# Fewer filler matmuls ahead of the first projection, two small loads moved to another queue, one GpSimd rounding step moved into the scan

### Which function is being tuned?

```python
def reference(x, ctx, g_xattn, g_ffn, ...):            # x (4,256,256), ctx (4,256,128)
    x = x + tanh(g_xattn[0]) * scan_layer(ctx, layernorm(x))
    x = x + tanh(g_ffn[0]) * quantized_ffn(layernorm(x))   # weights rounded to float8_e4m3
    x = x + tanh(g_xattn[1]) * attention(layernorm(x), ctx)
    x = x + tanh(g_ffn[1]) * experts(layernorm(x))         # 8 experts, top 2, and a shared one
    return x

def scan_layer(ctx, z):
    x = einsum('bld,ed->bel', ctx, in_proj_w)              # the first projection, 128 -> 256
    x = silu(causal_conv4(x) + conv_b)                     # u
    dt_low, Bm, Cm = split(einsum('bdl,ed->bel', x, x_proj_w), [8, 24], axis=1)
    dt = softplus(dt_proj_w @ dt_low + dt_proj_b)
    A = -exp(A_log)                                        # (256, 16)
    for t in range(256):                                   # state is (b, 256, 16)
        state = state * exp(dt[t] * A) + (dt[t] * x[t]) * Bm[t]
        y[t] = sum_n(state * Cm[t])
    return swapaxes((y + D * x) * silu(z), 1, 2)
```

### What was edited?

The first group of fillers goes from five of 256 columns and one of 128 to two of 256 and two of 128; the second group, four of 128 columns ahead of the dt product, is left out. `small` (136 KB) and `keys` (192 KB) leave ScalarE's queue for SyncE's, `small` right behind `start`, `keys` behind `xz`; `dtw` is now the only load that ScalarE issues. The exponential that makes `negA` moves behind the softplus terms on ScalarE. The third rounding step of piece 0 moves on GpSimd from ahead of the diagonals to between two products of the scan.

```diff
-            for name, dst, src in (("start", st_in[:, :], start), gate_up(0), ("wkv", wkv[:, :], w_kv), ("wkvd", wkvd[:, :], w_kvd), ("xz", xzs[:, :, :], xz),
-                                   ("cons", con[:, :], cons), ("wq", wqT[:, :, :], w_q), gate_up(1)):
+            for name, dst, src in (("start", st_in[:, :], start), ("small", cst[:, :], small_c), gate_up(0), ("xz", xzs[:, :, :], xz),
+                                   ("keys", kin[:, :, :], keysT), ("wkv", wkv[:, :], w_kv), ("wkvd", wkvd[:, :], w_kvd), ("cons", con[:, :], cons), ("wq", wqT[:, :, :], w_q), gate_up(1)):
                 load(name, dst, src)
@@ gpsimd
                     g.tensor_scalar(sp_m[:, e, :], sp_x[:, e, :], SMALL, None, ALU.is_gt).then_inc(sem["sp_mask"], 1)
-                rounding_step(0, 2)
                 for i in range(3):
                     diagonals(i)
@@ gpsimd
             def pieces():
+                yield T["scan"] + T["d"] * 9.2 + 1
+                rounding_step(0, 2)
                 yield T["scan"] + T["d"] * 12.2 + 1
                 rounding_step(6, 0)
@@ scalar
-                for name, dst, src in (("small", cst[:, :], small_c), ("dtw", dtws[:, :], dtw), ("keys", kin[:, :, :], keysT)):
-                    a.dma_start(dst, src).then_inc(came[name], 16)
+                a.dma_start(dtws[:, :], dtw).then_inc(came["dtw"], 16)
@@ scalar
                 a.preload_act_table_set("natural_log_exp_and_others")
-                al = vec[:, V_AL:V_AL + 2 * NS].rearrange("p (a n) -> p a n", a=2)
-                a.activation(negA[:, :, :], al, ACT.Exp).then_inc(sem["act_const"], 1)
                 softplus_terms(0)
                 a.wait_ge(sem["c_ps"], 1)
                 a.activation(c_row[:, :], ps[0:NS, CPB, L - OWN:L], ACT.Copy).then_inc(sem["c_row"], 1)
                 u_copy(1)
                 softplus_terms(1)
+                al = vec[:, V_AL:V_AL + 2 * NS].rearrange("p (a n) -> p a n", a=2)
+                a.activation(negA[:, :, :], al, ACT.Exp).then_inc(sem["act_const"], 1)
@@ tensor
                 pe.wait_ge(sem["zero"], 1)
-                keep_up(7, 5, D)
-                keep_up(7, 1)
+                keep_up(7, 2, D)
+                keep_up(7, 2)
                 loaded(pe, "start")
@@ tensor
                     pe.matmul(ps[:, DTP[e], 0:L], ident, vec[:, V_DTB + e:V_DTB + e + 1].to_broadcast([P, L]), start=True, stop=False)
-                keep_up(7, 4)
                 pe.wait_ge(sem["setup"], 1)
```

### What does the profiler show before the change?

The page is one execution under the profiler, slowest core; times in us unless marked ns, Lnnn a source line. Parts: engine busy times, 40 slices in busy tenths (PEclk is TensorE's granted clock), DMA queues, the critical chain, the costliest instruction groups (busy, mean ns, idle before and its releaser), DMA issues.

```text
span 99.3 us, 1952 instructions; the slowest of 8 cores (98.8 to 99.5 us)
## 1 busy us (share of the span) xinstructions
PE 91.2 (92%) x722; PEld 75.8 (76%) x722; DVE 58.6 (59%) x119; ACT 60.6 (61%) x147; POOL 50.8 (51%) x68
## 2 busy tenths in 40 slices
PE   5999998899999999789999899867999999999980
PEld 4777776688988997578999899556998656777860
DVE  1008489999997999499942604792295584302110
ACT  0517998999999999659854337016856424415400
POOL 7100799998999859899999770810000200000000
PEclk9999999999999999999999999999999999999999
DMA  2979922699999999960000000000000000000001
GB/s 49 301 194 316 307 107 73 212 342 276 310 327 313 330 330 322 364 226 12 0 0 0 7 0 0 0 0 7 0 7 0 0 0 0 0 0 0 0 0 53
DMA packets 2936, 11.87 MB, mean 119 GB/s; under 512 B 344, under 2 KB 872, under 8 KB 2544
## 3 DMA queue, kind: packets, MB, share of 16 engines
q1 hardware_dynamic: 2624, 11.41, 36.4%
q10 hardware_dynamic: 304, 0.35, 1.1%
HBM read 11.62 MB, written 0.14 MB: 118 GB/s over the span
## 4 chain that ended last, share of the span: by engine, by line
PE 66%; POOL 17%; DVE 6%; issue 5%; ACT 3%; DVEq 0%; POOLq 0%
PE ps L1203 12%; PE ps L1191 6%; POOL diag L418 6%; PE ps L1044 6%; PE ps L925 5%; PE ps L1035 4%; PE ps L1137 4%; PE ps L1016 4%; POOL pb L375 4%; PE ps L1062 3%; PE ps L1125 2%; DVE mxf L822 2%; PE ps L1144 2%; POOL sp_m L364 2%; PE ps L1094 2%
## 5 line engine op out<-in xcount | busy, mean ns | idle before, releaser
L768 DVE TENSOR_TENSOR_SCAN hb<-dA,ps 128x512 f32<-128x512 f32 x15 | 17.5, 1208 | 1.2 <-PE ps L1016 0.6
L1016 PEld LDWEIGHTS ps<-diag,duT 128*128 128x128 f32 x96 | 12.2, 192 | 1.6 <-ACT duT L609 0.7
L605 ACT ACTIVATE dA<-dt_sb,negA 128x255 f32<-128x255 f32 x30 | 13.1, 500 | 0.2 <-DVE hb L768 0.2
L1203 PE MATMUL ps<-w13s,bT 128*128 128x352 f32 (+1 forms) x40 | 13.0, 465 | 0.0
L1016 PE MATMUL ps<-diag,duT 128*128 128x128 f32 x96 | 12.4, 276 | 0.5 <-ACT duT L609 0.5
L375 POOL TENSOR_TENSOR pb<-hb,csb 128x256 f32<-128x256 f32 x15 | 10.7, 734 | 1.5 <-DVE hb L768 1.4
L1203 PEld LDWEIGHTS ps<-w13s,bT 128*128 128x128 f32 x40 | 7.2, 190 | 3.6 <-DVE xmean L899 0.5
L339 POOL TENSOR_SCALAR mags<-mags 128x512 f32<-128x512 f32 x4 | 6.0, 1488 | 7.6 <-ACT mags L638 7.6
L1035 PE MATMUL ps<-pb,cst 128*128 128x256 f32 x32 | 9.4, 387 | 0.0
L589 ACT ACTIVATE raw_gu<-ps,r 128x176 f32<-128x176 f32 x10 | 4.1, 407 | 7.9 <-PE ps L1203 7.9
L876 DVE SCALAR_TENSOR_TENSOR csb<-ps,rt,raw_gu 128x176 f32<-128x176 f32 x8 | 3.1, 398 | 7.3 <-ACT raw_gu L589 7.3
(11 more groups left out here) (232 smaller groups left out, 200.3 us busy)
## 6 DMA issues: line engine op xcount, KB each, us to landing
w13s<-in_w SPq DMA_DIRECT2D x2, 1764.0 KB, 18.5
w2s<-in_w SPq DMA_DIRECT2D x1, 1792.0 KB, 25.1
raw_gu<-in_w_gu SPq DMA_DIRECT2D x3, 512.0 KB, 9.1
raw_dn<-in_w_dn SPq DMA_DIRECT2D x1, 768.0 KB, 10.7
csb<-c_rows SPq DMA_DIRECT2D x1, 704.0 KB, 7.6
wo<-in_w_o SPq DMA_DIRECT2D x1, 512.0 KB, 11.6
con<-in_cons SPq DMA_DIRECT2D x1, 406.0 KB, 9.2
csb<-c_rows SPq DMA_DIRECT2D x1, 320.0 KB, 5.7
```

Of the source, the lines that this page charges most:

```text
L605: a.activation(dA[:, n % 3, e, 1:L], dt_sb[:, e, 1:L], ACT.Exp, scale=negA[:, e, n:n + 1]).then_inc(sem["dA"], 1)
L768: v.tensor_tensor_scan(flat(hb[:, n % 3]), flat(dA[:, n % 3]), ps[:, input_bank(n), :], 0.0, ALU.mult, ALU.add).then_inc(sem["h"], 1)
L1016: mm = pe.matmul(to, duT[:, t, e * P:e * P + P], diag[:, t, DIAG.index(n), :], start=True, stop=True)
L1203: mm = pe.matmul(ps[:, GB[g % NG], 0:w], bT[:, k, :], w13s[:, k, o:o + w], start=(k == 0), stop=(k == K2 - 1))
```

### How fast was the old version?

| quantity | value |
|---|---|
| median of 3 runs | 102.69 us (101.63 to 103.36) |
| profiled execution, its own time | 101.39 us |
| span of its slowest core (3) | 99.5 us |
| PE busy | 91.4 us, 92% |
| VectorE, ScalarE, GpSimd busy | 58.6, 60.7, 50.8 us |
| TensorE busy from 21.5 to 32 us, of 10.50 | 10.25 us |
| GpSimd busy in the same stretch | 10.10 us |
| TensorE busy from 32 to 42 us, of 10.00 | 9.90 us |
| GpSimd and VectorE busy in the same stretch | 8.18, 8.53 us |
| bytes moved from 10 to 12.5 us, and from 12.5 to 15 us | 309 and 93 GB/s |

### What happened to the run time?

The kernel now needs 1.2% more time.

The changed kernel took 103.36 us (median of 21 runs, 101.96 to 107.0) against 101.7 us before (21 runs); the ratio to before is 1.0121, 95% interval 1.009 to 1.0152. It became 1.2% slower. The forecast was 101.2 us. The medians take in all runs and the ratios only the fast ones of each kernel (within 1.5% of its fastest, with both dies alike; 11 of the 21 runs of the changed kernel), so the ratio is smaller here than the quotient of the medians.

A forecast was written before the change was run, and what follows sets the result against it. The prediction took the opening's serial chain, from first projection through the C rows' DRAM trip to GpSimd's first product, as the bound, with TensorE full behind it: 102.69 minus about 1.5 gives 101.2 us, 8 times in 10 between 100.2 and 102.3.

The forecast's parts named there:

- The projection starts about 2.3 us earlier: Opening on TensorE: with four fillers left, they end near 3.8 us instead of 6.24, so the first projection starts 2.3 us earlier.
- the forecast's 1.5 us: Whole kernel: the gain from the earlier opening, about 1.5 us, carried through the scan to the end.
- The wc product, which ran while the speed rose, will now run wholly at the lower speed; its end near 7.35 us: Opening on TensorE: wc product wholly at the lower speed, ending near 7.35 us instead of 8.7.
- The C rows were to come 1.7 us earlier: Opening chain: second silu about 1.5 us earlier; with the 0.23 us exponential out, C rows about 1.7 us earlier.
- The rival: TensorE in the opening: lower speed through dt and C products takes 3 to 4 us more, about 104.5 us; chance 0.06.
- The write of the C rows may wait and win slightly less: 1.6 us: C rows' trip through DRAM: queue carries weights until about 13.2 us, write ready near 12.4 may wait; gain 1.6 us.
- The rounding step in the scan costs about nothing: Scan on GpSimd: the moved rounding, 1.26 us, costs about nothing, as GpSimd is ahead after 32 us and TensorE sets the pace.
- The sum: Whole kernel: 102.69 us minus about 1.5 gives 101.2 us.

### Why was the prediction wrong?

The main cause of the measured outcome is the cut of the fillers, and the step of the prediction that failed is TensorE's clock. The prediction let the clock rise at the same time as before, on every core; with few fillers it rose at times between about 4 and 13.4 us, different from core to core, and the kernel's time is that of the slowest core. Cutting the first group of fillers alone, in the kernel before, cost 3.0% (1.7 to 4.3%) and left four of eight cores at the lower clock until 13 to 14 us, at 101.6 to 103.8 us, while the other four took 97.2 to 99.3; putting both groups back into the changed kernel, with all its other edits, brought it to 0.9989 of the kernel before (0.9933 to 1.0045) and the cores to 98.3 to 99.9 us on average. The late rise is not the whole loss: a second term, the late C rows, is told below.

The steps of the prediction, one by one; core numbers are those of the profile of the changed kernel, where nothing else is said.

- "The projection starts about 2.3 us earlier." Nearly right: it started at 3.90 to 4.57 us against 6.03 us on seven of eight cores before. But the prediction took it that the first load, `start`, had long been there. That held on the core it read (3.87 us); over the eight cores before it came between 3.87 and 6.23 us. That the projection could start early on all cores is owed to the new queues: with few fillers and the old queues one core got `start` only at 6.0 us. On three of eight cores the gain arrived: they took 97.0 to 97.3 us, about 2 us under the 98.8 to 99.5 us of before and more than the forecast's 1.5 us. Part of that is luck: spreading the C rows took 3.7 to 3.9 us on them against 4.6 to 6.0 us before, and the prediction had no such gain.

- "The wc product, which ran while the speed rose, will now run wholly at the lower speed; its end near 7.35 us." This step failed, and both ways. The wc product multiplies two small weight matrices for dt, on 8 of TensorE's 128 rows. The reading beneath it was already wrong: four overlapping records of the projection take 2.07 us at the lower speed and 1.03 us at the higher (with the fillers back), so 1.65 us shows the rise within the projection, and the wc product of before, 1.12 us, ran wholly at the higher. In the changed kernel the clock rose before the wc product on six cores, which ended it at 6.15 to 6.88 us. On cores 1 and 3 it rose near 13.4 us, and the projection, the wc product, the bias product and the dt products took 2.07, 2.07, 2.08 and 3.62 us (dt before: 1.89); the wc product ended there at 8.0 to 8.1 us. The C rows were to come 1.7 us earlier: on the six they were copied at 11.7 to 12.6 us against 13.5 to 14.1 before, on the two late cores at about 14.5. Those two cores took 99.8 us, 2.8 us more than core 0. The Trainium skill, TensorE: Matmul & The Clock Gate, section Part 1: The HAM clock gate, says that one kernel shows different numbers of slow matmuls from run to run; the traces agree, here from core to core within one execution. The same passage puts the penalty of the ramp at under 1% of a typical kernel; here it is 2.8 of 99.8 us, 2.8%, and the measurement decides.

- The rival, "with fewer fillers TensorE stays at the lower speed through the dt and C products, about 104.5 us", is what happened, but only on some cores (two of eight in the profile), and it was given 0.06. That was the misjudged chance. The fillers had looked like pure delay; with them the clock rose early on every core. How they do it is shown only in part: TensorE was busy without a gap on the late cores too. With the 128-row bias product put ahead of the 8-row wc product all eight cores rose before 8 us in both profiles taken with this order; with the wc product first and few fillers, two to four of eight didn't, in the profiles of four kernels. So what runs behind the fillers matters, not only that something runs. That it is the number of rows, and not something else in the order, is argued and not shown.

- "The write of the C rows may wait and win slightly less: 1.6 us." Right in kind, too small in size. The write took 2.2 to 3.1 us instead of 1.39 on five cores, and spreading the rows took 5.4 us on two of the early cores and 3.7 to 4.1 on the others. On core 6, whose clock rose early, the rows were there at 20.9 us, against 18.3 on core 0, and it ended at 99.7 us against 97.0. With the second load of weights (512 KB) moved behind the C rows the write took 1.4 to 1.7 us everywhere, yet the ratio moved only from 1.0121 to 1.0067 (0.9986 to 1.0148). The Trainium skill, DMA: Bandwidth & Descriptors, section Queues, rings and completion order, says that each DMA engine takes its descriptors in ring order; that the write is shorter when these weights are queued behind it agrees.

- Not in the prediction at all: ScalarE takes the magnitudes of the first weights ahead of the second silu. Before, it came to them at 9.4 to 10.0 us without a wait. Now it comes there up to 2 us earlier, and the weights, behind `small` in the queue, are not always there: it stood 0.64, 1.25 and 1.06 us on cores 2, 4 and 6. A faster opening ran into a transfer that had had slack.

- "The rounding step in the scan costs about nothing." Borne out: on core 0 TensorE took 22.5 us from its first product of the scan to the end of the scan (16.91 to 39.44), on the kernel before's core 3 23.0 us (18.86 to 41.91), and from there both need 57.6 us to their ends. With the fillers back and this step still in the scan the ratio was 0.9989.

- The sum was made for one core. The chain of one core gave a fair gain for that core, but with eight cores the time follows the spread: mean core 99.0 before and 99.2 after, slowest 99.8 and 100.9 us. In the profile the two late cores ended at 99.8 us, hardly above the 99.5 of the slowest core before; what went beyond was core 4 at 101.0 us, an early core with late C rows and a second fall of the clock: granted clock 0.51 from 62.9 to 66.3 us, where its second set of score products took 2.06 us instead of 1.15. Such falls are about as frequent before as after (the mean clock was under 0.99 on 38 of 184 cores of the runs behind the ratios before and on 20 of 88 after), so they don't explain the difference. Among the cores without one, 12 of 68 took over 100 us after and none of 146 before. Which of these rose late isn't recorded, as only one run of each kernel was traced; in the trace with the weights moved behind the C rows a core that rose late and had no second fall took 101.5 us.

How the loss divides between the late clock and the late C rows is not shown. With the 128-row product first, so that no core rose late, the ratio was still 1.0103 (1.004 to 1.0166); but this order also delays the wc copy, so it is no clean removal. With both delays taken out at once (128-row product first, weights behind the C rows) the slowest core fell from 100.9 to 99.6 us and the ratio to before from 1.0121 to 0.9953 (0.9881 to 1.0025). So the two together account for the loss; taking them out doesn't give back the whole gain of the best core. What keeps it is seen in part: the wc copy comes later in this order, and three of eight cores fell to a granted clock of 0.51 to 0.52 from 10.7 to 14.1 us after a wait of 0.69 us. Why spreading the C rows takes 3.6 to 4.1 us on some cores and mostly over 5 on others stayed open.

### What carries over to other kernels?

Filler matmuls ahead of the first real product can be worth more than the time that they block: cut them only after looking at the durations of the first products on every core, not on one. They can also cover a load that comes at different times on different cores. Where the time is that of the slowest of eight cores, a change that makes three cores 2 us faster and leaves others where they were, or behind, is no gain. And when an opening is pulled forward, list the transfers that had slack in it: each may be the next wait.

### What did the runs show of the hardware that was not expected?

- TensorE can be busy and stay at the lower clock: with few fillers it worked without a gap from 1.18 to beyond 9.9 us (core 4 of the kernel before with only the first group of fillers cut) and stayed at 1.2 GHz, while in the kernel before it was at 2.4 GHz by 7.9 us on all eight cores.
- The clock can be lost again within the opening: after an 8-row product and a wait of 0.69 us the granted clock was 0.51 to 0.52 from 10.7 to 14.1 us (three of eight cores with the 128-row product first and the weights behind the C rows).
- Two small loads (136 and 192 KB) in a second queue go with a late first transfer in the first queue: in the three kernels that had them there ScalarE began on `start` (288 KB) between 3.8 and 6.2 us, and each had one core at 6.0 us or later; in the five kernels that had them behind it in its own queue it began between 3.5 and 4.6 us on all 40 cores. With few fillers the new queues were worth 2% of the kernel.
